# The hand-over from gate and up to down: sixteen units of h quantised ahead, no barrier, four banks

### Which function is being tuned?

```python
xn = layernorm(x)                                   # x: 4 x 4096 x 2048, float32
out = x + attn(xn, Wq, Wk, Wv, Wo) + ffn(xn, w_gate, w_up, w_down)
# attn: q, k, v = xn Wq', xn Wk', xn Wv';  (q * cumsum(k * v) * denom) Wo'
# ffn, with d_ff = 8192:
def bitlinear(x, w):                                # int8 per row, ternary weights
    return quant_act(x) @ quant_weight(w).T
def quant_act(x):
    scale = max(max|x| over the row, 1e-5) / 127
    return clip(round(x / scale), -128, 127) * scale
gate = sigmoid(bitlinear(x, w_gate))
up = bitlinear(x, w_up)
return bitlinear(gate * up, w_down)                 # h = gate * up is quantised by row
```

### What was edited?

It moves where `h` is quantised and changes the buffers, the banks and the order of the first part of down. The sixteen units of block 0 that come first use rows of the first half, whose maxima are known once the eighth chunk has passed; they are loaded and quantised during the last chunk of gate and up (`EARLY`), into memory that the last weights of up and one of gate's inputs no longer need (`h_e`, over `cacc`). Three buffers of `h_in` take them; the first four parts of down's weights are loaded there too. The scales of tiles 0 to 3 are computed at the begin of that chunk, the others at its end. Barrier 6 is gone from all engines; TensorE waits for the last evictions instead. Units 0 to 23 are transposed into four banks (4 to 7) in place of two, eight of them ahead of the first part and then four at a time ahead of single parts, and VectorE's order of units and sums is written out. The first operation of a unit now writes in place (`h_t` is gone).

```diff
@@ -160,9 +160,10 @@
-        ds, cacc, dw, h_in, h_t, h_q = lay(
-            0, ("ds", 8 * 8192, BF16), ("cacc", 4 * 2048, F32), ("dw", 4 * 4096, FP8),
-            ("h_in", 4 * 1024, F32), ("h_t", 1024, F32), ("h_q", 4 * 1024, BF16))
+        cacc, ds, h_r, dw, h_in = lay(
+            0, ("cacc", 4 * 2048, F32), ("ds", 8 * 8192, BF16), ("h_r", 4 * 1024, BF16),
+            ("dw", 4 * 4096, FP8), ("h_in", 4 * 1024, F32))
+        h_e = cacc.bitcast(BF16)
...
               for i in range(8)]
@@ -204,7 +205,7 @@
         d_hr = [sem(f"d_hr{i}") for i in range(4)]
-        v_hr, v_hq, t_hq, s_hq = sem("v_hr"), sem("v_hq"), sem("t_hq"), sem("s_hq")
+        v_hq, t_hq, s_hq = sem("v_hq"), sem("t_hq"), sem("s_hq")
         d_dw = [sem(f"d_dw{i}") for i in range(4)]
...
         d_acc = [sem(f"d_acc{i}") for i in range(8)]
@@ -312,6 +313,26 @@
             return b, quad, p, c, 4 * b + 2 * p + quad // 2
+        EARLY = {120: (0, 1), 121: (2, 3), 122: (4, 5, 6), 123: (7, 8), 124: (9, 10, 11), 125: (12, 13),
+                 126: (14, 15)}
+        def h_place(u):
+            if u < 16:
+                return u % 3, u // 3 + 1, u - 3
+            k = (u - 13) % 4
+            return k, (u - 16) // 4 + 1 + (6, 5, 5, 0)[k], {16: -1, 17: 15, 18: 13, 19: 14}.get(u, u - 4)
+        def h_grid(u):
+            if u < 24:
+                return h_e[:, u % 16 * 1024:u % 16 * 1024 + 1024]
+            return h_r[:, u % 4 * 1024:u % 4 * 1024 + 1024]
+        def h_bank(u):
+            return pb[4 + u % 4 if u < 24 else 6 + u % 2].bitcast(BF16)
         def sync_prog(e):
@@ -471,10 +492,39 @@
                 load_a(0, p)
+            def load_h(u):
+                _, quad, _, c, tile = unit_place(u)
+                k, _, before = h_place(u)
+                if before >= 0:
+                    e.wait_ge(v_hq, before + 1)
+                e.dma_start(out=h_in[:, k * 1024:k * 1024 + 1024],
+                            in_=bass.AP(h_d, (tile // 2 * NPC + 2 * c) * 128 * 2048 + quad * 512,
+                                        [[2048, 128], [128 * 2048, 2], [1, 512]])).then_inc(d_hr[k], 16)
+            def load_dw(b, n):
+                at = 56 * b + n
+                if at >= 4:
+                    e.wait_ge(t_sub, at - 3)
+                k, j, sub = parts_of(b)[n]
+                e.dma_start(out=dw[:, at % 4 * 4096:(at % 4 + 1) * 4096],
+                            in_=wdc_d[DOWN_ORDER[k] - 1, j, sub, :, :]).then_inc(d_dw[at % 4], 16)
             for n in range(2 * NPC):
...
                     step = n * 4 + p
+                    if step == 60:
+                        e.wait_ge(t_m, 7 * 120)
+                        for k in range(2):
+                            e.wait_ge(d_hs[k], 16 * 16)
+                        for u in range(3):
+                            load_h(u)
+                        for k in range(4):
+                            load_dw(0, k)
+                    if step >= 60:
+                        for u in ((3, 4), (5, 6, 7, 8, 9), (10, 11, 12, 13, 14), (15,))[step - 60]:
+                            load_h(u)
                     e.wait_ge(v_h, 4 * step + 4)
...
                                 in_=uc[:, step % 2 * 2048:(step % 2 + 1) * 2048]).then_inc(d_hs[step % 2], 16)
@@ -483,34 +533,16 @@
                         load_a(1, p)
+            e.wait_ge(v_ev, 8 * 128)
+            for u in range(16, 22):
+                load_h(u)
+            for u in range(22, 32):
+                load_dw(0, u - 18)
+                load_h(u)
+            for n in (14, 15):
+                load_dw(0, n)
             for k in range(2):
                 e.wait_ge(d_hs[k], 16 * 4 * NPC)
-            barrier(e, 6)
-            def load_h(u):
-                _, quad, _, c, tile = unit_place(u)
-                if u >= 4:
-                    e.wait_ge(v_hr, u - 3)
-                e.dma_start(out=h_in[:, u % 4 * 1024:u % 4 * 1024 + 1024],
-                            in_=bass.AP(h_d, (tile // 2 * NPC + 2 * c) * 128 * 2048 + quad * 512,
-                                        [[2048, 128], [128 * 2048, 2], [1, 512]])).then_inc(d_hr[u % 4], 16)
-            def load_dw(b, n):
-                at = 56 * b + n
-                if at >= 4:
-                    e.wait_ge(t_sub, at - 3)
-                k, j, sub = parts_of(b)[n]
-                e.dma_start(out=dw[:, at % 4 * 4096:(at % 4 + 1) * 4096],
-                            in_=wdc_d[DOWN_ORDER[k] - 1, j, sub, :, :]).then_inc(d_dw[at % 4], 16)
-            for u in range(4):
-                load_h(u)
-            for n in range(4):
-                load_dw(0, n)
-            for u in range(4, 32):
-                load_h(u)
-                if u >= 8 and u % 2 == 1:
-                    load_dw(0, 4 + (u - 8) // 2)
             for b in range(4):
...
                     v = n - (16 if b == 0 else 0)
@@ -672,26 +704,35 @@
                             last.then_inc(t_m, 1)
-            barrier(e, 6)
+            e.wait_ge(s_cp, 3 * 128)
+            e.wait_ge(v_ev, 8 * 128)
...
                 e.wait_ge(v_hq, u + 1)
-                if u >= 2:
+                if u >= 24:
                     e.wait_ge(s_hq, u - 1)
-                bank = pb[6 + u % 2].bitcast(BF16)
+                elif u >= 4:
+                    e.wait_ge(s_hq, u - 3)
                 for j in range(8):
-                    last = e.transpose(bank[:, j * 128:(j + 1) * 128],
-                                       h_q[:, u % 4 * 1024 + j * 128:u % 4 * 1024 + (j + 1) * 128],
-                                       id16[:, :])
+                    last = e.transpose(h_bank(u)[:, j * 128:(j + 1) * 128],
+                                       h_grid(u)[:, j * 128:(j + 1) * 128], id16[:, :])
                 last.then_inc(t_hq, 1)
+            units_before = {(0, 0, 0): range(0, 8), (0, 1, 0): range(8, 12), (0, 1, 1): range(12, 16),
+                            (0, 2, 0): range(16, 20), (0, 2, 1): range(20, 24), (1, 0, 1): range(24, 28),
+                            (1, 1, 1): range(28, 32)}
             for b in range(4):
...
                     g, at = (b * 7 + k) * 2 + j, 56 * b + n
-                    if b == 0 and k < 2 and j == 0:
-                        for u in range(16 * k + 4 * sub, 16 * k + 4 * sub + 4):
+                    if b == 0 and (k, sub, j) in units_before:
+                        for u in units_before[k, sub, j]:
                             hidden_transposes(u)
+                    if b == 0 and (k, sub, j) == (1, 0, 0):
+                        e.wait_ge(s_hq, 22)
                     if sub == 0 and g >= 3:
...
                         if k0 < 2:
@@ -955,10 +996,42 @@
+            def hidden(u):
+                tile = unit_place(u)[4]
+                k, used, _ = h_place(u)
+                x = h_in[:, k * 1024:k * 1024 + 1024]
+                e.wait_ge(d_hr[k], 16 * used)
+                then(e.tensor_scalar(out=x, in0=x, scalar1=tRR[:, tile:tile + 1], scalar2=MAGIC,
+                                     op0=ALU.mult, op1=ALU.add))
+                if u in (14, 15):
+                    e.wait_ge(t_m, 14 * 62)
+                elif 16 <= u < 24:
+                    e.wait_ge(t_hq, u - 15)
+                elif u >= 28:
+                    e.wait_ge(t_hq, u - 3)
+                e.tensor_scalar(out=h_grid(u), in0=x, scalar1=MAGIC - 128.0, scalar2=MAGIC,
+                                op0=ALU.max, op1=ALU.subtract).then_inc(v_hq, 1)
+                e.wait_ge(v_hq, u + 1)
+            def hidden_scales(t0, t1):
+                m, r, d = tHM[:, t0:t1], tRR[:, t0:t1], tSCD[:, t0:t1]
+                e.wait_ge(v_seq, seq.n)
+                then(e.tensor_reduce(out=m, in_=tHX[:, 16 * t0:16 * t1].rearrange("p (t c) -> p t c", c=16),
+                                     axis=AX, op=ALU.max))
+                then(e.tensor_scalar(out=m, in0=m, scalar1=EPS, scalar2=None, op0=ALU.max))
+                then(e.reciprocal(out=d, in_=m))
+                then(e.tensor_scalar(out=r, in0=d, scalar1=QMAX, scalar2=None, op0=ALU.mult))
+                then(e.tensor_scalar(out=d, in0=m, scalar1=tS[:, 10:11], scalar2=None, op0=ALU.mult))
             for n in range(2 * NPC):
...
                     step = n * 4 + p
+                    if step == 60:
+                        hidden_scales(0, 4)
                     for w in range(2):
...
                         a1, a2, a3 = (gcp[q % 2 * 3 + c][:, :] for c in range(3))
@@ -987,6 +1060,9 @@
                         e.tensor_tensor(out=c11, in0=c11, in1=ps[6], op=ALU.add).then_inc(v_ev, 1)
+                        if w == 0:
+                            for unit in EARLY.get(q, ()):
+                                hidden(unit)
                     e.wait_ge(s_sg, 4 * step + 4)
...
                     for c in range(4):
@@ -1001,31 +1077,9 @@
                                                op=ALU.max, apply_absolute_value=True))
-            e.wait_ge(v_seq, seq.n)
```

(54 more changed lines are left out.)

### Where does the old version spend its time?

One profiled execution on the slowest core, in us unless ns is written; L12 is line 12 of the kernel. 1 busy time (PEld: TensorE's weight loads), 2 busy tenths in 40 slices (PEclk: granted clock), 3 DMA queues, 4 the chain that ended last, 5 costly groups with the idle time before them and its releaser, 6 DMA issues.

```text
span 6527.4 us, 79522 instructions; the slowest of 8 cores (6488.2 to 6527.4 us)
## 1 busy us (share of the span) xinstructions
PE 6217.7 (95%) x30601; PEld 2926.5 (45%) x30601; DVE 3469.2 (53%) x4424; ACT 1389.1 (21%) x2070; POOL 96.9 (1%) x108
## 2 busy tenths in 40 slices
PE   8989999699999999999979999999999999699998
PEld 3444544444444444444434444444444444344443
DVE  5012122877777777777742213666666666454421
ACT  4345656500000000000021101222222222212200
POOL 0000000000000000000000000000000000000000
PEclk9999999699999999999989999999999999799999
DMA  6779999476576666666564435323333322686865
GB/s 166 183 230 319 333 323 314 150 194 178 166 190 182 166 189 179 177 183 180 147 187 127 109 79 163 131 89 136 141 125 135 136 96 81 211 239 226 256 168 143
DMA packets 350179, 1162.88 MB, mean 178 GB/s; under 512 B 25456, under 2 KB 115568, under 8 KB 293744
## 3 DMA queue, kind: packets, MB, share of 16 engines
q1 hardware_dynamic: 306224, 1078.10, 53.4%
q0 software_dynamic: 14208, 50.34, 4.9%
q10 hardware_dynamic: 29376, 29.36, 1.4%
HBM read 937.50 MB, written 236.98 MB: 180 GB/s over the span
## 4 chain that ended last, share of the span: by engine, by line
PE 79%; DMA 13%; DVE 3%; ACT 2%; issue 1%; SPq 1%; another core or an unknown queue 1%; DVEq 0%; POOL 0%; ACTq 0%; POOLq 0%
PE pb L671 24%; PE pb L707 11%; PE pb L600 10%; PE pb L601 10%; PE pb L602 10%; DMA sm_in<-wf 9%; PE pb L642 3%; PE pb L643 3%; PE pb L644 3%; DMA dw<-wdc_s 1%; PE pb L532 1%; PE pb L533 1%; PE pb L534 1%; DMA gm_in<-wf 1%; ACT sm_in L1171 1%
## 5 line engine op out<-in xcount | busy, mean ns | idle before, releaser
L600 PE MATMUL pb<-S,qkv_hi 128*128 128x512 bf16 x3072 | 1165.2, 379 | 10.0 <-DVE qkv_lo L877 10.0
L601 PE MATMUL pb<-S,qkv_hi 128*128 128x512 bf16 x3072 | 1165.2, 379 | 0.0
L602 PE MATMUL pb<-S,qkv_lo 128*128 128x512 bf16 x3072 | 1165.0, 379 | 0.0
L707 PE MATMUL pb<-dw,ds 128*128 128x512 fp8e4 x3584 | 820.0, 388 | 62.9 <-DMA dw<-wdc_s 33.9
L671 PE MATMUL pb<-gate,ga 128*128 128x512 fp8e4 x3584 | 784.0, 379 | 1.2 <-ACT stage L1239 1.2
L671 PE MATMUL pb<-up,ga 128*128 128x512 fp8e4 x3584 | 784.0, 379 | 0.0
L707 PEld LDWEIGHTS pb<-dw,ds 128*128 128x128 bf16 x3584 | 351.9, 100 | 486.7 <-issue 107.0
L671 PEld LDWEIGHTS pb<-gate,ga 128*128 128x128 bf16 x3584 | 350.6, 98 | 424.3 <-issue 1.7
L671 PEld LDWEIGHTS pb<-up,ga 128*128 128x128 bf16 x3584 | 350.7, 98 | 422.8
L562 PE MATMUL pb<-uh,wt_h 128*128 128x512 bf16 (+3 forms) x1280 | 441.4, 350 | 28.2 <-DVE wt_l L780 19.0
L600 PEld LDWEIGHTS pb<-S,qkv_hi 128*128 128x128 bf16 x3072 | 300.7, 98 | 373.2 <-issue 11.3
(11 more groups left out here) (133 smaller groups left out, 6090.9 us busy)
## 6 DMA issues: line engine op xcount, KB each, us to landing
q_in<-wf SPq DMA_DIRECT2D x192, 1024.0 KB, 8.3
sm_in<-wf SPq DMA_DIRECT2D x320, 512.0 KB, 13.0
dw<-wdc_s SPq DMA_DIRECT2D x224, 512.0 KB, 4.5
h_s<-uc SPq DMA_DIRECT2D x64, 1024.0 KB, 4.0
h_in<-h_s SPq DMA_DIRECT2D x128, 512.0 KB, 6.6
gate<-wgc_s SPq DMA_DIRECT2D x16, 3584.0 KB, 16.3
up<-wuc_s SPq DMA_DIRECT2D x16, 3584.0 KB, 25.1
gm_in<-wf SPq DMA_DIRECT2D x64, 512.0 KB, 4.6
```

The source lines that it names most:

```text
L600: e.matmul(acc[:, :], qkv_hi[:, wc], S1[:, mv], start=(dt == 0), stop=False)
L601: e.matmul(acc[:, :], qkv_hi[:, wc], S2[:, mv], start=False, stop=False)
L602: last = e.matmul(acc[:, :], qkv_lo[:, wc], S1[:, mv], start=False, stop=(dt == NE - 1))
L707: last = e.matmul(pb[g % 3 * 2 + p][:, :], ds[:, a0:a0 + 128], dw[:, w0:w0 + 512], start=(kt == 0), stop=(kt == 31))
```

### What were the times without the change?

| what | value |
|---|---|
| profiled execution, its time | 6528.9 us |
| its span on the slowest core | 6527.4 us (cores 6488.2 to 6527.4) |
| TensorE matmul busy | 6217.7 us, 95% |
| VectorE busy | 3469.2 us, 53% |
| ScalarE busy | 1389.1 us, 21% |
| matmuls of gate and up (L671) | 2 x 784.0 us, 379 ns each |
| matmuls of down (L707) | 820.0 us, 388 ns each; 62.9 us idle before them |
| chain of waits | PE 79%, DMA 13%, DVE 3%, ACT 2% |

### Did it help?

Change in run time: -1.0%.

| | before | after |
|---|---|---|
| median of six executions, us | 7047.4 (6528.6 to 7324.9) | 7202.6 (6463.6 to 7234.7) |
| the executions that are compared, us | 6528.6, 6532.2 | 6463.6, 6466.9 |
| ratio of these | | 0.990, 95% interval 0.9858 to 0.9943 |

The change makes the kernel 65 us faster, 1.0% (6530.4 less 6465.3, the means of the second line). In most executions of either kernel one die or both had a lower granted clock (0.869 to 0.873 in the profiled execution after, which took 7219.2 us, against 0.98), which lifts both medians and is left out of the ratio.

What follows compares the result with a forecast made beforehand. TensorE's order of work was taken as the path. Savings of 24 us (first matmul), 22 (pauses) and 14 (clock) sum to 60, giving 6469 us against the profiled 6528.9, 8 in 10 between 6435 and 6510.

Steps and rivals of the forecast that it cites:

- The level: Whole kernel: 6469 us against the profiled 6528.9, 8 in 10 between 6435 and 6510.
- The first matmul of down, 24 us earlier: Between gate and up's end and down: sixteen units ready early bring down's first matmul to about 5552.5 from 5576.3.
- The seven later pauses, 22 us: Early down: seven pauses of 5.9 us become six bursts of about 2.5 and one wait of 4, saving 22 us.
- The clock, 14 us: Early down: the low clock's cost, 2.1 us in each of eight pairs of parts, is mostly returned, 14 us.
- The reason given for the pauses: Early down: TensorE's 59 us of waits are for units, sums and the evictions that pace two banks.
- No price under gate and up: Last chunk of gate and up: 16 units of 1.8 us fit on VectorE, busy 57.2 of 90 us.
- The way to 6562 us: Last chunk: VectorE's evictions fall behind, 29 us of units show on TensorE, its clock falls to 0.60, 64 us more.
- A few us back to transfers: Down's begin: h and weights want some 215 GB/s, near the 205 before, so a few us may be lost.

Runs made afterwards that it cites:

- the first profile and in the second: Two profiles of the unchanged change; the second ran beside the kernel before: 893.3 us from up's last matmul to down's last, against 890.3 in the first.

### Why the forecast of the change was right, and of the level not

The measured outcome is 1.0% faster, 65 us, with an interval of 0.57% to 1.42%. Its main cause is what stands ahead of down's matmuls once gate and up end. With units of h quantised before that, the first matmul of down comes 24 us earlier; and with these units TensorE can transpose each group of four one or more parts before the sum made of it is needed, so that eight waits for sums (29.0 us) fall to one (3.1 us), and with the pauses the low clock goes. With the units quantised early but transposed in the old order (no barrier, four banks for the early units), the time from gate and up's last matmul to down's last was 929.8 us against 955.9 before: 26 of the 66 us. The new order, with its order of loads, gives the other 40 (890.3). Transposing the units of the first eight parts right ahead of the parts that read their sum cost 23 us of them again (913.4). The rest was not tried by itself; what the traces show is that this kernel has four waits for a sum where the old order throughout has eight.

Of the 66 us, 24 are idle time of TensorE ahead of down's first matmul (29.2 us before and 5.1 after), 24 are its idle time from there to 160 us behind up (29.1 and 5.3), and 17 are its busy time, for as many matmuls and transposes as before (863.1 and 846.3; medians of the cores).

- **The level, missed.** The forecast was 6469 us "against the profiled 6528.9", 8 in 10 between 6435 and 6510. The median of six executions after is 7202.6 us, outside it. The step that failed is the start of the sum: it took one execution, 6528.9 us, as the kernel's level, with 6787.6 and 7307.1 us on record beside it, and sized its range by the terms of the change alone. The runs show in its place that four in six executions of either kernel are far longer: 6787.6 to 7324.9 us before, 7202.6 to 7234.7 after. What makes them so was not tried. As a difference the forecast held: 60 us less was forecast, 65 measured, and the executions compared took 6463.6 and 6466.9 us.
- **The first matmul of down, 24 us earlier: right.** It came 9.8 us behind up's last matmul in place of 33.6 on the same core, 23.8 us. The chain was as said: last addition, products and maxima, scales, sum.
- **The seven later pauses, 22 us: right in kind, small.** Before each later group of matmuls TensorE transposes four units and waits. Seven such pauses of 6.1 us, 42.7 in all, became six of 15.1 in all on core 6 (14.5 to 16.9 on the others): 28 us. Bursts of four units were put at 2.5 us; four of them took 1.8 us, the fifth, paced by copies, 3.2. The last was put at 2.5 and a wait of 4 for its units, and took 4.7 us (4.1 to 6.5 on the others); the longest wait for a unit was 1.8 us on core 6.
- **The clock, 14 us: right.** The first 272 matmuls of down took 77.0 us of busy time before and 63.2 after on core 6.
- **The reason given for the pauses was partly wrong.** The banks were named beside the sums as what paces the pauses; with two banks put back down's last matmul came at 889.0 us, no later. A pause was the chain transpose, copy, sum ahead of the matmuls, and the lead, not the banks, took it off.
- **No price under gate and up: right.** VectorE went from 61.8 to 84.1 us busy in the last 96 us (sixteen units of 0.75 and 0.69 us are 23), TensorE stayed at 96.0 of 96, and gate and up took 1546.9 us before, and after on a core at the full clock. The way to 6562 us did not open.
- **A few us back to transfers: right.** In the 35 us behind up DMA moved 241 GB/s, where some 215 were put and 228 stood before; behind the first 160 us TensorE waited 32.8 us for weights where it had waited 30.7 (core 6).
- **What the clock did.** In the 35 us behind up it was 0.56 and is 0.95, in the 25 after that 0.86 and 1.00, of two levels, 1.2 and 2.4 GHz. The Trainium skill, TensorE: Matmul & The Clock Gate, section "HAM oscillation — how this bites in real kernels", tells of a kernel whose short groups of matmuls each end in a longer wait for a transfer, and whose clock falls again at every one. In this case the waits are for a sum and shorter than the groups (2.7 us in pauses of 6.1, between groups of 8.4 to 9.9), and the clock falls all the same: 0.56 to 0.86 with eight such waits, 0.95 to 1.00 with one.
- **The barrier**, which the change's title names, is worth nothing that can be seen here: put back alone, it moved the first matmul by 5.2 us and the last by less than the cores differ (889.6 against 890.3).

### What carries over to other kernels?

Where matmuls need an operand that goes through transpose, copy and sum on three engines, look in the timeline at what stands between the transposes and the matmuls that use them: if nothing does, the whole chain is a pause in every group, however fast each engine is. Making inputs early helps the first group alone; the gain for the others comes from placing other groups' matmuls between, which early inputs allow. And count no time for a barrier or a bank until the stretch behind it is seen to keep it: here 5.2 us at the begin of down were gone at its end, and with two banks 5 us of longer bursts.

### What was not expected of the hardware?

Within one execution the figure for down differs between cores by 19 us before (942.9 to 962.0) and by 6 after. Before, the first matmul alone comes 30.2 to 36.8 us behind up; after, at 9.8 on every core.

Transposes did not hold the clock up alike. In the change, 9.8 us with transposes and waits, the longest 3.1 us, stand between up's last matmul and down's first, and the clock fell on each core at about the end of them: 0.95 or 0.90 in the first 35 us (core 6 in the first profile and in the second). With two banks the same 9.8 us hold the same transposes further apart, with no wait over 1.3 us, and it stayed at 1.00 on all eight cores. The Trainium skill, TensorE: Matmul & The Clock Gate, section "Part 4: PE-mode transpose", says that the full clock does not engage for transposes, as they do not count as busy time in the same way. The 0.95 and 0.90 fit that; the 1.00 does not, so here transposes alone did not bring the clock down. Whether the wait of 3.1 us did was not tried by itself.
